# A DLRM tower on one core: setup stages placed in the tick grid, the dense part of the first layer computed once for three groups, and new orders on three engines

## What was changed

The setup stages of TensorE, ScalarE and VectorE no longer stand ahead of the grid. They are placed in it at negative ticks (the grid now starts at tick -24 and ends at 150), behind or between the first quads, and the weights' spread matrix comes ahead of the dense projection. Transposes are 20 ticks ahead of their pair and not 16, the products with the spread matrix 13 and not 8; the combining, the gram products and the flat layer move to smaller lags too. The dense part of the first layer is computed for groups 0 to 2 by `dense_layer`, with 384 columns to a matmul, and copied with its bias to `dense1` by ScalarE; VectorE adds it to the rest of the layer (`first_layer_sums`), and ScalarE's rectifier is one instruction of 512 columns in place of four. The last group keeps its old form. The scaling of `wl` goes from VectorE to ScalarE. The tail that is written out is longer, and its order is new. The limit of three quads for the gathers stays.

In the diff, the lags that the grid gives to the larger stages are shown pairwise, and the remaining ones are left out.

```diff
-END = 190
+START, END = -24, 150
...
+        dense1 = sb("dense1", [P, H1 // P, (NG - 1) * GROUP])
...
                     if half == 0:
                         wait_if_any(pe, multiplied, i + 1 - NTU)
+                    if half == 0 and i == 0:
+                        pe.wait_ge(l_proj, 16)
+                    if half == 0 and i == 1:
+                        pe.wait_ge(mbd_ready, 1)
                     mm = pe.transpose(TU[i % NTU][:, P * half:P * half + P],
                                       emb[:, 4 * i + 2 * half:4 * i + 2 * half + 2, :].rearrange("p t d -> p (t d)"), ident)
                 mm.then_inc(t_done, 1)
...
             def spread_products(i):
                 pe.wait_ge(embT_ready, i + 1)
+                if i == 0:
+                    pe.wait_ge(mbd_ready, 1)
                 for half in range(2):
                     mm = pe.matmul(TU[i % NTU][:, QUAD + P * half:QUAD + P * half + P],
                                    embT[:, i % 2, P * half:P * half + P], mbd[:, :], start=True, stop=True)
...
                     if g < NG - 1:
                         wait_if_any(pe, y_ready, g)
                     if g == 0:
+                        pe.wait_ge(d1_ready, H1 // P)
                         pe.wait_ge(wl5_ready, 1)
                         pe.wait_ge(wl_ready, KC)
                 if k < KC:
...
                     mm = pe.transpose(f_bank(g)[:, P * c:P * c + P], znorm[:, P * c:P * c + P], ident)
                 mm.then_inc(tz_done, 1)
+            def dense_layer(m):
+                if m == 0:
+                    pe.wait_ge(l_late, 16 * 12)
+                    pe.wait_ge(wl5_ready, 1)
+                wait_if_any(pe, d1_ready, m)
+                for c in range(DENSE // P):
+                    mm = pe.matmul(PF[:, 0:(NG - 1) * GROUP], w1[:, 3 + c, P * m:P * m + P], denseT[:, c, 0:(NG - 1) * GROUP],
+                                   start=(c == 0), stop=(c == DENSE // P - 1))
+                mm.then_inc(d1_done, 1)
+
             def mlp1(g, m):
                 pe.wait_ge(zT_ready, g + 1)
-                for c in (3, 4, 0, 1, 2):
-                    rhs = zT[:, c, :] if c < 3 else denseT[:, c - 3, GROUP * g:GROUP * (g + 1)]
-                    mm = pe.matmul(layer1(g, m), w1[:, c, P * m:P * m + P], rhs, start=(c == 3), stop=(c == 2))
-                mm.then_inc(m1_done, 1)
+                for c in range(3):
+                    mm = pe.matmul(layer1(g, m), w1[:, c, P * m:P * m + P], zT[:, c, :], start=(c == 0), stop=(c == 2))
+                if m == H1 // P - 1:
+                    mm.then_inc(m1_done, 1)
             def mlp1_dense(g, m):
                 for c in (3, 4):
...
             def mlp2(g):
                 if g < NG - 1:
-                    pe.wait_ge(h1_ready, (g + 1) * (H1 // P))
+                    pe.wait_ge(h1_ready, g + 1)
                     for m in range(H2 // P):
                         for c in range(H1 // P):
                             mm = pe.matmul(layer2(g, m), w2[:, c, P * m:P * m + P], h1[:, c, :],
...
-            bias_sums()
-            x_projected()
-            spread_matrix()
-            x_transposes()
-            transposes(0)
-            spread_products(0)
-            transposes(1)
-            for tick in range(END):
-                for g in groups_at(tick, 50, NG - 2):
+            for tick in range(START, END):
+                for g in groups_at(tick, 41, NG - 2):
...
+                for i in quads_at(tick, -20):
+                    transposes(i)
-                for i in quads_at(tick, -16):
-                    transposes(i)
-                for i in quads_at(tick, -8):
-                    spread_products(i)
+                for i in quads_at(tick, -13):
+                    spread_products(i)
+                for step in pairs_at(tick, -2):
+                    combine(step)
-                for step in pairs_at(tick, 1):
-                    combine(step)
+                for m in blocks_at(tick, 2):
+                    project(m)
-                for m in blocks_at(tick, 5):
-                    project(m)
-                for m in blocks_at(tick, 17):
-                    gram_products(m, 0)
+                for m in blocks_at(tick, 12):
+                    gram_products(m, 0)
                 for m in blocks_at(tick, 14):
                     gram_products(m, 1)
+                if tick == -22:
+                    spread_matrix()
+                if tick == -19:
+                    x_projected()
+                if tick == -2:
+                    x_transposes()
+                if tick == -2:
+                    bias_sums()
+                if tick == -2:
+                    x_sums()
-                if tick == 5:
-                    x_sums()
                 if tick == 20:
                     folded_weights()
-                for g in groups_at(tick, 43, NG - 2):
-                    flat_layer(g, 0)
+                for g in groups_at(tick, 40, NG - 2):
+                    flat_layer(g, 0)
+                for m in pairs_at(tick, 45, H1 // P):
+                    dense_layer(m)
-                for g in groups_at(tick, 77, NG - 2):
-                    mlp1(g, 0)
+                for g in groups_at(tick, 63, NG - 2):
+                    mlp1(g, 0)
...
+            flat_layer(last - 2, 3)
+            combine(STEPS - 14)
+            flat_layer(last - 2, 4)
+            gram_products(end - 5, 0)
+            spread_products(QUADS - 5)
+            project(end - 4)
+            z_transposes(last - 2)
+            transposes(QUADS - 4)
+            combine(STEPS - 13)
+            gram_products(end - 5, 1)
+            combine(STEPS - 12)
+            mlp1(last - 2, 0)
+            mlp1(last - 2, 1)
+            mlp1(last - 2, 2)
+            combine(STEPS - 11)
+            mlp1(last - 2, 3)
+            gram_products(end - 4, 0)
+            spread_products(QUADS - 4)
+            transposes(QUADS - 3)
+            combine(STEPS - 10)
+            gram_products(end - 4, 1)
+            spread_products(QUADS - 3)
+            combine(STEPS - 9)
+            project(end - 3)
+            mlp2(last - 2)
+            transposes(QUADS - 2)
+            combine(STEPS - 8)
+            combine(STEPS - 7)
+            spread_products(QUADS - 2)
+            combine(STEPS - 6)
+            combine(STEPS - 5)
+            project(end - 2)
+            transposes(QUADS - 1)
+            gram_products(end - 3, 0)
             combine(STEPS - 4)
             combine(STEPS - 3)
+            mlp3(last - 2)
+            gram_products(end - 3, 1)
             spread_products(QUADS - 1)
...
             gram_products(end - 2, 0)
             project(end - 1)
             gram_products(end - 2, 1)
             flat_layer(last - 1, 0)
             flat_layer(last - 1, 1)
+            flat_layer(last - 1, 2)
             combine(STEPS - 2)
             combine(STEPS - 1)
-            flat_layer(last - 1, 2)
             flat_layer(last - 1, 3)
             flat_layer(last - 1, 4)
+            project(end)
             gram_products(end - 1, 0)
-            project(end)
-            mlp1_dense(last, 0)
             z_transposes(last - 1)
-            mlp1_dense(last, 2)
+            gram_products(end - 1, 1)
             mlp1_dense(last, 1)
-            gram_products(end - 1, 1)
-            mlp1(last - 1, 0)
             gram_products(end, 0)
             gram_products(end, 1)
+            mlp1(last - 1, 0)
+            mlp1_dense(last, 2)
             mlp1(last - 1, 1)
+            mlp1_dense(last, 3)
+            mlp1(last - 1, 2)
             mlp1(last - 1, 3)
-            mlp1(last - 1, 2)
             flat_layer(last, 0)
             flat_layer(last, 1)
             flat_layer(last, 2)
...
-            mlp1_dense(last, 3)
+            mlp1_dense(last, 0)
...
                     a = act.activation(zT[:, c, :], f_bank(g)[:, P * c:P * c + P], ACT.Identity, scale=glbl[:, 0, c:c + 1], bias=glbl[:, 1, c:c + 1])
                 a.then_inc(zT_ready, 1)
+            def dense_copy(m):
+                if m == 0:
+                    act.wait_ge(l_late, 16 * 12)
+                act.wait_ge(d1_done, m + 1)
+                act.activation(dense1[:, m, :], PF[:, 0:(NG - 1) * GROUP], ACT.Identity, bias=b1[:, m:m + 1]).then_inc(d1_ready, 1)
+
             def h1_relu(g):
                 if g < NG - 1:
-                    act.wait_ge(m1_done, (g + 1) * (H1 // P))
-                for m in range(H1 // P):
-                    if g == NG - 1:
-                        act.wait_ge(m1_done, g * (H1 // P) + m + 1)
-                    act.activation(h1[:, m, :], layer1(g, m), ACT.Relu, bias=b1[:, m:m + 1]).then_inc(h1_ready, 1)
+                    act.wait_ge(h1_sum_ready, g + 1)
+                    act.activation(h1[:, :, :], h1[:, :, :], ACT.Relu).then_inc(h1_ready, 1)
+                else:
+                    for m in range(H1 // P):
+                        act.wait_ge(m1_done, g + m + 1)
```

(310 more changed lines are left out.)

40 lines of the change are left out of this document (1 added, 39 removed).

## What the kernel has to compute

```python
def layer_norm(x, g, b):
    m = jnp.mean(x, axis=-1, keepdims=True)
    v = jnp.mean(jnp.square(x - m), axis=-1, keepdims=True)
    return (x - m) * jax.lax.rsqrt(v + EPS) * g + b

e = jnp.stack([tbl_f[ids[:, f]] for f in range(26)], axis=1)   # 512 x 26 x 64
x = layer_norm(dense_t @ Wd.T, gd, bd)                         # 512 x 128
y = layer_norm(jnp.einsum('bnd,ed->bne', e, Ws), gs, bs)       # 512 x 26 x 128
y = jnp.einsum('bne,pn->bep', y, Wsi)                          # 512 x 128 x 32
y = layer_norm(y, gsi, bsi)
T = jnp.concatenate([x[:, None, :], jnp.swapaxes(y, 1, 2)], axis=1)
Z = jnp.einsum('bnd,bmd->bnm', T, T)                           # 33 x 33 a sample
z = layer_norm(Z[:, TRIL_I, TRIL_J] @ Wl.T, gl, bl)[:, :384]
h = jnp.concatenate([z, dense_t], axis=1)
h = jnp.maximum(h @ W_top1 + b_top1, 0.0)                      # 640 -> 512
h = jnp.maximum(h @ W_top2 + b_top2, 0.0)                      # 512 -> 256
out = h @ W_top3
```

## Baseline

| what | value |
|---|---|
| time, median of 3 runs | 226.65 us (226.04 to 227.26) |
| the profiled execution | 226.13 us, span of its trace 224.3 us |
| busy: PE / PEld / DVE / ACT / POOL | 162.2 / 115.5 / 120.3 / 76.6 / 108.4 us |
| first and last indirect gather start | 5.0 us and 172.1 us |
| chain that ended last, shares of the span | PE 39%, unknown queue 24%, DVE 18%, issue 9%, ACT 6% |

### Profiler output for the unedited kernel

One profiled execution on the slowest core, in us unless ns is written; L12 is line 12 of the kernel. 1 busy time (PEld: TensorE's weight loads), 2 busy tenths in 40 slices (PEclk: granted clock), 3 DMA queues, 4 the chain that ended last, 5 costly groups with the idle time before them and its releaser, 6 DMA issues.

```text
span 224.3 us, 3366 instructions
## 1 busy us (share of the span) xinstructions
PE 162.2 (72%) x1221; PEld 115.5 (52%) x1221; DVE 120.3 (54%) x326; ACT 76.6 (34%) x222; POOL 108.4 (48%) x139
## 2 busy tenths in 40 slices
PE   0645816389736957644994499689887999998985
PEld 0623413253516643514662488465556787577574
DVE  2653622074635681753883356559676597676310
ACT  2032201050504512503430444443353574464152
POOL 2778777367670666571667066536566000252000
PEclk9995695559995875895899679999999999999999
DMA  6495111011110101121011001211111120000000
GB/s 208 99 375 204 23 25 29 18 22 23 22 25 7 23 21 29 41 67 35 12 26 27 10 18 37 71 41 23 23 26 25 26 53 20 0 4 0 0 0 3
DMA packets 9730, 9.78 MB, mean 44 GB/s; under 512 B 3665, under 2 KB 7377, under 8 KB 9458
## 3 DMA queue, kind: packets, MB, share of 16 engines
q1 hardware_dynamic: 5954, 5.18, 7.5%
q0 software_dynamic: 3328, 3.41, 7.2%
q10 hardware_dynamic: 432, 0.97, 1.3%
HBM read 7.98 MB, written 0.00 MB: 36 GB/s over the span
## 4 chain that ended last, share of the span: by engine, by line
PE 39%; another core or an unknown queue 24%; DVE 18%; issue 9%; ACT 6%; DMA 2%; ACTq 0%
PE pc L441 6%; PE pz L477 6%; PE pf L509 5%; DVE y_ms L982 4%; PE tu L424 4%; PE pf L492 3%; PE py L462 3%; DMA denseT<-denseT_dram 2%; DVE T L991 2%; ACT gram L723 2%; DVE u_sum L965 2%; PE pf L565 2%; PE pf L528 2%; PE py L492 2%
## 5 line engine op out<-in xcount | busy, mean ns | idle before, releaser
L376 POOL DMA_INDIRECT emb<-tables_dram,rows_at x104 | 100.3, 964 | 66.6 <-PE tu L416 28.9
L477 PE MATMUL pz<-T 128*64 128x67 f32 x512 | 25.4, 248 | 24.3 <-ACT gram L723 19.6
L477 PEld LDWEIGHTS pz<-T 128*64 128x64 f32 x512 | 20.8, 154 | 33.5 <-issue 27.9
L441 PE MATMUL pc<-wbd,emb 128*128 128x192 f32 (+4 forms) x128 | 33.2, 378 | 0.9 <-DVE emb L976 0.6
L424 PE MATMUL tu<-mbd,embT 128*128 128x128 f32 x104 | 20.8, 332 | 16.2 <-issue 10.2
L441 PEld LDWEIGHTS pc<-wbd,emb 128*128 128x128 f32 x128 | 22.7, 228 | 16.7 <-issue 13.6
L723 ACT ACTIVATE gram<-pz 128x268 f32<-128x268 f32 x32 | 12.4, 387 | 51.3 <-remote 43.8
L424 PEld LDWEIGHTS tu<-mbd,embT 128*128 128x128 f32 x104 | 17.9, 233 | 21.4 <-issue 14.8
L982 DVE TENSOR_REDUCE y_ms<-ysq 128x16 f32<-128x512 f32 x32 | 20.4, 679 | 10.0 <-ACT ysq L712 8.3
L962 DVE TENSOR_TENSOR prod<-tu,emb 128x256 f32<-128x256 f32 x26 | 10.8, 417 | 23.9 <-remote 18.5
L991 DVE TENSOR_TENSOR T<-py,y_r 128x512 f32<-128x512 f32 x32 | 20.7, 688 | 0.6
(11 more groups left out here) (140 smaller groups left out, 209.5 us busy)
## 6 DMA issues: line engine op xcount, KB each, us to landing
emb<-tables_dram,rows_at POOLq DMA_INDIRECT x104
z<-gram SPq DMA_DIRECT2D x48, 32.0 KB
w<-w_dram SPq DMA_DIRECT2D x1, 1280.0 KB
wl<-wl_dram SPq DMA_DIRECT2D x1, 1024.0 KB
denseT<-denseT_dram ACTq DMA_DIRECT2D x1, 512.0 KB, 5.5
w<-w_dram SPq DMA_DIRECT2D x1, 512.0 KB
comb_w<-comb_w_dram ACTq DMA_DIRECT2D x1, 311.0 KB, 3.4
sel<-sel_dram SPq DMA_DIRECT2D x1, 240.0 KB
```

What stands on the lines that cost most here:

```text
L376: pool.indirect_dma_start(emb[:, 2 * pair + half, :], None, t["tables"], bass.IndirectOffsetOnAxis(ap=rows_at[:, 2 * g + half, j:j + 1], a ...
L441: mm = pe.matmul(PC[m % NPC][:, :, :].rearrange("p b c -> p (b c)")[:, col:col + n], of, wbd[:, :, :].rearrange("p b c -> p (b c)")[:, at: ...
L477: mm = pe.matmul(PZ[2 * PR * h:2 * PR * h + 2 * PR, ITEMS * b:ITEMS * (b + 1)], of[:, 0:2 * PR], of, start=True, stop=True)
```

## Timing with the edit

The kernel now needs 4.5% less time.

The changed kernel takes 219.27 us (median of 10 runs, 214.72 to 223.91) and the kernel before 227.08 us (median of 10, 223.71 to 229.76). The ratio is 0.955, with a 95% interval of 0.943 to 0.966. Single runs of the kernels that issue the gathers spread over up to 6%, and the ratios take of each kernel only the runs within 1.5% of its fastest while the medians take all, so the two can differ by two per cent.

A forecast was written before the change was run, and what follows sets the result against it. The prediction took a loop, not one full engine, to pace the kernel up to the last gather, and TensorE's work and order to bound the late part. Gains of 6, 3 and 3 us: 226.65 - 12 = 214.6 us, range 203 to 227.

The forecast's parts named there:

- The setup term: Start of the kernel: first quad's spread products start earlier, without 7.9 us of work ahead of them; 6 us counted.
- The dense term: First layer: dense work for groups 1 and 2 moves out of TensorE's full stretch; about 3 us gained.
- The term for the shorter tail: End of the kernel: fewer combines and one projection less behind the last transposes; about 3 us gained.
- The adds lie beside the path: The adds on VectorE, like the scaling on ScalarE, were taken to lie beside the path; no size given.
- The pace: Up to the last gather: a loop paces the kernel; GpSimd idle 28.9 us for transposes, 10.4 us for an unknown releaser.
- The way to the other side: TensorE's program: transposes further ahead wait for gathers and hold up ready products; 13 us added, 233 us; slower 0.13.

The follow-up runs named there:

- the new orders alone: Changed kernel with the first layer's dense part undone and the setup stages ahead of the grid again; 222.28 us, ratio 0.993 to the kernel before.

## Looking back

### Why the time came out as predicted, for partly other reasons

The forecast was 214.5 us, 203 to 227, from a gain of 12 us; the kernel takes 219.27 us in place of 227.08, by the ratio 4.5% or 10 us. The direction and most of the size were right, but the terms of the sum were not, and that they came near the measured gain together is partly luck: the largest came to nothing, and the second was larger than I had it.

- **The setup term, 6 us, failed.** I took it that the first quad's products start earlier when 7.9 us of dense projection and x transposes no longer stand ahead of them. They start at 18.44 us, before at 18.46: TensorE waited 5.1 us for the second half of the quad's rows, and the projection then ran for 3.6 us between the transposes and the products. The first block was copied at 44.7 us, before at 36.8, and with the setup put back ahead of the grid at 30.6. That kernel took 214.9 us, inside the range of the changed kernel (213.5 to 227.2). The term is nothing that can be shown.
- **The dense term, 3 us, was mis-sized.** Without the dense part the changed kernel took 222.25 us, ratio 0.990; with it the ratio was 0.955 and, in a second set of runs, 0.965. So it is worth 2.6 to 3.6% by the ratios, 6 to 8 us, and 3 us by the medians; these are from different chips. On one chip in the same rounds, with the setup ahead of the grid in both, it is 222.28 against 214.88 us, 7.4 us. I had counted only TensorE's records of groups 1 and 2. Between the merges of groups 0 and 2 most was saved in waiting: TensorE was idle about 8 us with the dense part and about 12 us without, in three traces each.
- **The term for the shorter tail, 3 us, was near in size for the tail, but left out where its work goes.** From the last transposes to the end took 43.2 us before, 40.8 us with the new orders alone and 38.6 us in the changed kernel. With plain transfers in place of the gathers it fell from 43.2 to 38.6 us too, but there the last transposes came 3.8 us later (133.6 and not 129.8 us). The orders alone gave a ratio of 0.993, some 1.5 us, and 3.6 us by the medians.
- **"The adds lie beside the path" may hold only in the new order.** With the dense part alone in the order of before, the kernel took 231.67 us beside 224.28. Which of its stages costs this was not tried.
- **The pace was named, but not its cause.** I read the 28.9 and 10.4 us in which GpSimd stood idle as a loop between gathers and transposes. The loop is there, but what stretches it is that TensorE's completion signals come late while gathers run: the transposes' own signal, up to 10.0 us late in the kernel before, is what GpSimd waits for.
- **The way to the other side** (transposes that wait for gathers) is there but small: TensorE waited 7.0 us for rows and not 1.2, and 5.1 us of it is the first quad.
- Two figures were rounded wrongly, and nothing hangs on them: (100.3 + 27.0) / 104 is 1.22 us, and 226.65 + 13 - 6 is 233.7 us.

The main cause of the outcome: the change loses less time to what the gathers do to TensorE. With the gathers replaced by plain transfers (of other rows than the ids name) the kernel before takes 174.72 us and the changed one 174.31, so of the 8 to 10 us only 0.4 us are a better program in itself. The gathers cost the kernel before about 49 us (223.9 to 174.7) and the changed one about 44 (218.8 to 174.3). Most of the difference is there only with the dense part.

That it is not waiting for the rows was shown by issuing all gathers into a tile that nobody reads: 219.8 us, with TensorE's signals up to 10.3 us late again. What that time consists of can be read from the traces: in the kernel before 51.4 us of span, of which TensorE is idle 34.3 us more, and busy 17.1 us longer with the same matmuls, at a mean clock of 0.87 and not 1.00. That the late signals make the idle time is read from the waits that end with them, up to 10.3 us each, and no run has the gathers without the late signals. Nor was it parted whether the gather instructions on GpSimd or their transfers hold the signals up. Why the dense part helps more beside gathers (3 to 8 us) than without them (1.7 us), and does not in the old order, was not isolated; that each late signal holds up fewer ready matmuls is only argued.

### What to carry to other kernels

When every engine is idle and the profile names no releaser, set the semaphore's update against the end of the instruction that makes it, before looking for a better order. Take a suspected background stream away, and then bring it back with nobody reading it: the two runs tell waiting for its data from being slowed by its presence. A part of a change that pays in one order (222.3 to 214.9 us) can cost time in another (224.3 to 231.7 us by the medians), so it is timed in the order that it will run in. A shorter tail is no gain by itself: ask where the work went that it lost.

### What the runs showed of the hardware

- While GpSimd issued indirect gathers (one each 1.25 us), over half of TensorE's semaphore updates in the kernel before and the changed one (57 of 106 and 63 of 98) came 0.5 to 11 us after the end that the profile gives the matmul; those of ScalarE and VectorE came within 0.02 us. For matmuls that ended after the start of the last gather they were at most 1.5 us late, and without gathers at most 0.03 us. The Trainium skill (Perfetto Trace Analysis, "Per-instruction lifecycle: what the profiler-reported window actually captures") says that a matmul's end in the profile is an estimate and that its semaphore is updated only once PSUM has acknowledged all bytes. That agrees in that the shown end is no proof of a signal; the page gives no such delay as the 11.0 us here. Whether the matmuls themselves ended late or only their signals did is open.
- In the kernel before, 13 of the 15 updates that were over 4 us late came while GpSimd stood idle, 1.6 to 3.2 us after the end of its latest gather, and 12 of these in groups of two or three within 0.15 us. It looks as if the signals that are held back are let go when the gathers pause, and GpSimd pauses because the transposes' signal is one of them. In the changed kernel it is only 3 of 6, and no run tests it.
- The same page of the Trainium skill ("Identifying the Most-Contended Engine") says to optimise first the engine with the highest occupancy, and to judge TensorE by its weight loads and not by its matmul time. In the changed kernel that is VectorE (55% of the span), before TensorE's weight loads and GpSimd (50% each). No run made VectorE faster, so the trace neither bears this out nor refutes it; but an engine at 50% had hold of 44 us, through TensorE's signals, which its occupancy does not show.
- The stretches with little work on TensorE are also those at the lower clock: in the kernel before it was busy 9.8 us from 30 to 50 us, at a granted clock of 0.66 and then 0.50, and 8.75 us from 50 to 60 us, at 0.98. The mean granted clock was 0.87 and 0.89 with gathers and 1.00 and 0.97 without them (before and changed), and TensorE's busy time fell from 162.2 to 145.1 us in the kernel before with the same matmuls.
- The gathers seem to bring the spread too: 218.5 to 226.7 us in 12 runs of one kernel, and 174.26 and 174.36 us for two runs without them. But one kernel with gathers stayed within 214.2 and 216.6 us in six runs.
